# A graph-attention kernel whose first eight edge groups gather rows of x and project them on chip, with twelve gather slots and a rewritten prologue

### What does this kernel compute?

```python
Q_h = (x @ Wq + bq).reshape(N, H, D)
K_h = (x @ Wk + bk).reshape(N, H, D)
V_h = (x @ Wv + bv).reshape(N, H, D)
E = (edge_attr @ We + be).reshape(-1, H, D)
score = K_h[src_idx] * Q_h[dst_idx] / sqrt(D) * E
score = exp(clip(score.sum(-1, keepdims=True), -5.0, 5.0))
wV = segment_sum(V_h[src_idx] * score, dst_idx, N)
Z = segment_sum(score, dst_idx, N)
out = layernorm(x + (wV / (Z + 1e-06)).reshape(N, H * D))
```

### Which lines change?

The first eight groups gather 96-wide rows of x, straight from the input, during the prologue. TensorE transposes them and projects them to K and V, ScalarE copies the results into eight buffers of their own, and the loop reads these for groups 0 to 7. The other 395 groups gather from the K/V table as before, into twelve slots instead of four, so a gather waits for the message multiply of twelve groups earlier. Edge, Q and one-hot buffers keep four slots. In the prologue x has three buffers instead of two, staging out of PSUM is shared by ScalarE (three tiles, two copies) and VectorE (two tiles, two copies) instead of ten copies by ScalarE, Q parts are made and stored by one chunk instead of two, memsets move from GpSimd to VectorE, and ScalarE copies indices twelve groups ahead. The node phase loads x by chunk into three buffers, and y has three buffers, each waiting for its store. The engines' loops over groups have bodies of twelve groups, and the prologue and node phase are unrolled.

```diff
-LOOP_ITERATIONS = GROUPS // SLOTS
 SLOT_GROUPS = [len(range(s, GROUPS, SLOTS)) for s in range(SLOTS)]
+KV_SLOTS = 12
+X_GROUPS = 8
+X_TILES = X_GROUPS * GROUP_TILES
+LOOP_END = GROUPS // KV_SLOTS - 1
+KV_SLOT_GROUPS = [len(range(s, GROUPS, KV_SLOTS)) - (s < X_GROUPS) for s in range(KV_SLOTS)]
+POOL_FIRST = X_GROUPS + KV_SLOTS
+POOL_LOOP = (GROUPS - POOL_FIRST) // KV_SLOTS
 
...
+PART_A = 3
+X_BUFS = 3
+NODE_BUFS = 3
+NODE_HEAD = 112
...
+        x_kv = [sb(f"x_kv{g}", [P, GROUP_TILES, 2 * DIM]) for g in range(X_GROUPS)]
+        x_flip = sb("x_flip", [DIM + 1, GROUP])
+
+
+        idx = [sb(f"idx{s}", [P, GROUP_TILES], int32) for s in range(KV_SLOTS)]
+        kv = [sb(f"kv{s}", [P, GROUP_TILES, 2 * DIM]) for s in range(KV_SLOTS)]
...
+            pool.wait_ge(src_head_ready, 16)
+            for g in range(X_GROUPS):
+                for j in range(GROUP_TILES):
+                    t = GROUP_TILES * g + j
+                    nc.gpsimd.indirect_dma_start(
+                        out=x_kv[g][:, j, DIM:2 * DIM], out_offset=None, in_=x_nodes,
+                        in_offset=bass.IndirectOffsetOnAxis(ap=src_sb[:, t:t + 1], axis=0),
+                    ).then_inc(x_gathered[g], 16)
+                if g == 3:
+                    pool.wait_ge(low_ready, 1)
+                    nc.gpsimd.partition_all_reduce(low[:, 1:2], low[:, 0:1], P, bass.bass_isa.ReduceOp.max
+                                                   ).then_inc(low_all_ready, 1)
+                if g == 5:
+                    pool.wait_ge(low_all_ready, 1)
+                    pool.wait_ge(high_ready, 1)
+                    nc.gpsimd.partition_all_reduce(high[:, 1:2], high[:, 0:1], P, bass.bass_isa.ReduceOp.max
+                                                   ).then_inc(high_all_ready, 1)
...
+                def gather(s):
                     pool.wait_ge(idx_ready, group_count)
-                    if exists(i, u, -4):
-                        pool.wait_ge(msg_ready, done(p, i, u, -4))
-
                     pool.reg_add(group_count, group_count, 1)
                     for j in range(GROUP_TILES):
                         nc.gpsimd.indirect_dma_start(
-                            out=kv[u][:, j, :], out_offset=None, in_=kv_table,
-                            in_offset=bass.IndirectOffsetOnAxis(ap=idx[u][:, j:j + 1], axis=0),
-                        ).then_inc(kv_ready[u], 16)
-
-                all_groups(pool, step, 0, GROUPS - 1)
+                            out=kv[s][:, j, :], out_offset=None, in_=kv_table,
+                            in_offset=bass.IndirectOffsetOnAxis(ap=idx[s][:, j:j + 1], axis=0),
+                        ).then_inc(kv_ready[s], 16)
+
+                for g in range(X_GROUPS, POOL_FIRST):
+                    gather(g % KV_SLOTS)
+                with pool.Fori(0, POOL_LOOP) as i:
+                    for u in range(KV_SLOTS):
+                        pool.wait_ge(msg_ready, p * GROUPS + i * KV_SLOTS + (POOL_FIRST - KV_SLOTS + u + 1))
+                        gather((POOL_FIRST + u) % KV_SLOTS)
+                for g in range(POOL_FIRST + KV_SLOTS * POOL_LOOP, GROUPS):
+                    pool.wait_ge(msg_ready, p * GROUPS + (g - KV_SLOTS + 1))
+                    gather(g % KV_SLOTS)
 
...
                 pool.wait_ge(attn_ready, c + 1)
-                t = bass.ds(CHUNK * c, CHUNK)
-                nc.gpsimd.tensor_tensor(y[:, t, :], attn[h][:, :, :], x_res[:, t, :],
+                pool.wait_ge(residual_ready[h], 32 * (c // NODE_BUFS + 1))
+                if c >= NODE_BUFS:
+                    pool.wait_ge(out_written[h], 32 * (c // NODE_BUFS))
+                nc.gpsimd.tensor_tensor(y[h][:, :, :], attn[c % 2][:, :, :], x_res[h][:, :, :],
...
+            def stage_b(c):
+                h = c % 2
+                dve.wait_ge(table_ps_ready, 2 * c + 2)
+                if c >= 2:
+                    dve.wait_ge(kv_written[h], 16 * (c // 2))
+                nc.vector.tensor_copy(kv_stage[:, h, PART_A:CHUNK, :], banks[:, PART_A:CHUNK, 0:2 * DIM])
+                nc.vector.tensor_copy(q_rest[:, h, PART_A:CHUNK, :], banks[:, PART_A:CHUNK, 2 * DIM:3 * DIM]
+                                      ).then_inc(b_staged, 1)
+
...
-                        dve.wait_ge(kv_ready[u], 64 * slot_uses(0, i, u))
+                        if kv_of(i, u) is kv[u]:
+                            dve.wait_ge(kv_ready[u], 64 * kv_uses(i, u))
+                        else:
+                            dve.wait_ge(x_kv_ready, u + 1)
...
+            def stage_a(c):
+                h = c % 2
+                act.wait_ge(table_ps_ready, 2 * c + 1)
+                if c >= 2:
+                    act.wait_ge(kv_written[h], 16 * (c // 2))
+                    act.wait_ge(q_low_ready, c - 1)
+                nc.scalar.copy(kv_stage[:, h, 0:PART_A, :], banks[:, 0:PART_A, 0:2 * DIM])
+                nc.scalar.copy(q_rest[:, h, 0:PART_A, :], banks[:, 0:PART_A, 2 * DIM:3 * DIM]).then_inc(a_staged, 1)
+
...
+            for c in range(CHUNKS):
+                stage_a(c)
+                high_part(c)
+                if c >= 3:
+                    copy_x_kv(c - 3)
+                middle_part(c)
+                if c >= 2:
+                    copy_flip(c - 2)
+                if c == 3:
+                    act.wait_ge(src_ready, 16)
+                    for g in range(X_GROUPS, POOL_FIRST):
+                        copy_indices(g % KV_SLOTS, g)
+            copy_x_kv(X_GROUPS - 1)
 
...
+                    if exists(i, u) and exists(i, u, KV_SLOTS) and kv_of(i, u) is kv[u]:
+
+                        act.wait_ge(kv_ready[u], 64 * kv_uses(i, u))
+                        copy_indices(u, KV_SLOTS * i + (u + KV_SLOTS))
...
+            def flip_x(g):
+
+                pe.wait_ge(x_gathered[g], 64)
+                if g >= 1:
+                    pe.wait_ge(flip_ready, g)
+                for j in range(GROUP_TILES):
+                    last = nc.tensor.transpose(flip_ps[:, j * P:(j + 1) * P], x_kv[g][:, j, DIM:2 * DIM],
+                                               identity[:, :])
+                last.then_inc(flip_ps_ready, 1)
+
+            def project_x(g):
+
+                pe.wait_ge(flip_ready, g + 1)
+                if g >= 1:
+                    pe.wait_ge(x_kv_ready, g)
+                for j in range(GROUP_TILES):
+                    last = nc.tensor.matmul(x_kv_ps[:, j // 2, j % 2, :], x_flip[:, j * P:(j + 1) * P],
+                                            w_all[:, 0:2 * DIM], start=True, stop=True)
+                last.then_inc(x_kv_ps_ready, 1)
+
+            for c in range(CHUNKS):
+                pe.wait_ge(x_ready[c % X_BUFS], 16 * (c // X_BUFS) + 16)
+                project(c, range(PART_A), a_staged)
+                project(c, range(PART_A, CHUNK), b_staged)
+                if c >= 3:
+                    project_x(c - 3)
+                if c >= 2:
+                    flip_x(c - 2)
+            project_x(X_GROUPS - 1)
...
+            def load_residual(c):
+                h = c % NODE_BUFS
+                if c >= NODE_BUFS:
+                    sp.wait_ge(y_ready, c - NODE_BUFS + 1)
+                t = slice(CHUNK * c, CHUNK * (c + 1))
+                sp.dma_start(x_res[h][0:NODE_HEAD], x_rows[0:NODE_HEAD, t, :]).then_inc(residual_ready[h], 16)
```

More of the change, by code:

```diff
@@ L32, with gnn_resnorm @@
 assert TILES % GROUP_TILES == 0 and NODES % NODE_TILES == 0 and LAST_WINDOW + WINDOW <= NODES_PAD
-def gnn_resnorm(nc, x_tiles, x_rows, edge_tiles, src, dst, first_dst, weights, out):
+def gnn_resnorm(nc, x_tiles, x_nodes, x_rows, edge_tiles, src, dst, first_dst, weights, out):
     fp32 = mybir.dt.float32
@@ L109, in gnn_resnorm @@
         acc = sb("acc", [MSG, NODES_PAD])
-        x_res = node_rows[0:NODE_PARTITIONS]
+        x_res = [sb(f"x_res{h}", [NODE_PARTITIONS, CHUNK, DIM]) for h in range(NODE_BUFS)]
+        y = [sb(f"y{h}", [NODE_PARTITIONS, CHUNK, DIM]) for h in range(NODE_BUFS)]
         z = [sb(f"z{h}", [NODE_PARTITIONS, CHUNK, HEADS]) for h in range(2)]
@@ L147, in gnn_resnorm @@
         q_low_ready = sem("q_low_ready")
-        q_written = sem("q_written")
+        q_written = [sem(f"q_written{h}") for h in range(2)]
+        x_gathered = [sem(f"x_gathered{g}") for g in range(X_GROUPS)]
+        flip_ps_ready = sem("flip_ps_ready")
+        flip_ready = sem("flip_ready")
+        x_kv_ps_ready = sem("x_kv_ps_ready")
+        x_kv_ready = sem("x_kv_ready")
+        ones_ready = sem("ones_ready")
         ids_made = sem("ids_made")
@@ L158, in gnn_resnorm @@
         idx_ready = sem("idx_ready")
-        kv_ready = [sem(f"kv_ready{s}") for s in range(SLOTS)]
+        kv_ready = [sem(f"kv_ready{s}") for s in range(KV_SLOTS)]
         edge_ready = [sem(f"edge_ready{s}") for s in range(SLOTS)]
@@ L190, in gnn_resnorm @@
         y_ready = sem("y_ready")
-        out_written = sem("out_written")
+        residual_ready = [sem(f"residual_ready{h}") for h in range(NODE_BUFS)]
```

(139 more changed lines are left out.)

191 lines of the change are left out of this document (70 added, 121 removed).

### Where does the old version spend its time?

One profiled execution on the slowest core, in us unless ns is written; L12 is line 12 of the kernel. 1 busy time (PEld: TensorE's weight loads), 2 busy tenths in 40 slices (PEclk: granted clock), 3 DMA queues, 4 the chain that ended last, 5 costly groups with the idle time before them and its releaser, 6 DMA issues.

```text
span 2121.2 us, 41833 instructions
## 1 busy us (share of the span) xinstructions
PE 1826.1 (86%) x8210; PEld 1580.0 (74%) x8210; DVE 1223.4 (58%) x3399; ACT 306.6 (14%) x1385; POOL 1553.3 (73%) x1642
## 2 busy tenths in 40 slices
PE   6988888888888888888888888888888888888874
PEld 4877777777777777777777777777777777777763
DVE  5555555555555555555555555555555555555546
ACT  6111111111111111111111111111111111111114
POOL 2777777777777777777777777777777777777772
PEclk8555555555555555555555555555555555555555
DMA  7554454544545454545444454454544545554561
GB/s 254 157 132 133 131 134 131 134 132 132 133 130 134 131 134 132 132 133 131 133 131 134 130 134 133 131 133 131 135 132 132 134 131 133 131 134 130 134 160 50
DMA packets 205419, 285.63 MB, mean 135 GB/s; under 512 B 58816, under 2 KB 137667, under 8 KB 205283
## 3 DMA queue, kind: packets, MB, share of 16 engines
q0 software_dynamic: 77376, 158.57, 29.0%
q1 hardware_dynamic: 128032, 126.94, 21.2%
HBM read 274.28 MB, written 11.00 MB: 134 GB/s over the span
## 4 chain that ended last, share of the span: by engine, by line
POOL 27%; DMA 26%; DVE 23%; issue 16%; DVEq 7%; PE 1%; ACT 1%; POOLq 0%; SPq 0%; ACTq 0%
POOL kv L370 27%; DMA kv<-kv_table,idx 25%; DVE prod L475 5%; DVE score L496 5%; DVE msg L465 5%; DVEq L487 5%; DVE hot_bf L449 3%; DVE acc L491 1%; DVE prod L481 1%; DVEq L449 1%; DVE hot L456 1%; DVE clipped L503 1%; DVEq L491 0%; PE banks L670 0%; DVE stats L556 0%
## 5 line engine op out<-in xcount | busy, mean ns | idle before, releaser
L370 POOL DMA_INDIRECT kv<-kv_table,idx x1612 | 1532.0, 950 | 512.4 <-issue 423.5
L694 PE MATMUL banks<-w_all,edge 97*128 97x96 f32 x3224 | 806.2, 432 | 243.7 <-DVE prod L481 235.9
L694 PEld LDWEIGHTS banks<-w_all,edge 97*128 97x128 f32 x3224 | 717.9, 328 | 289.5 <-issue 208.0
L722 PEld LDWEIGHTS banks<-hot,msg 128*104 128x104 f32 x3224 | 657.5, 294 | 79.3 <-issue 69.8
L722 PE MATMUL banks<-hot,msg 128*104 128x32 f32 x3224 | 594.1, 349 | 1.6 <-DVE msg L465 1.5
L475 DVE TENSOR_TENSOR prod<-kv,banks 128x384 f32<-128x384 f32 x403 | 223.3, 554 | 617.5 <-DMA kv<-kv_table,idx 609.4
L712 PE MATMUL banks<-q_diag,hot_t 128*128 128x384 bf16 x1209 | 465.5, 523 | 3.9
L627 ACT ACTIVATE msg<-clipped 128x32 f32<-128x32 f32 x403 | 92.4, 229 | 1480.0 <-DVE clipped L503 1461.7
L481 DVE TENSOR_TENSOR prod<-prod,banks 128x384 f32<-128x384 f32 x403 | 223.0, 553 | 13.9
L465 DVE TENSOR_TENSOR msg<-kv,msg 128x384 f32<-128x384 f32 x403 | 222.1, 551 | 1.5 <-ACT msg L627 1.5
L496 DVE TENSOR_REDUCE score<-prod 128x32 f32<-128x384 f32 x403 | 220.0, 546 | 0.1
(11 more groups left out here) (48 smaller groups left out, 166.7 us busy)
## 6 DMA issues: line engine op xcount, KB each, us to landing
edge<-in_edge_tiles SPq DMA_DIRECT2D x403, 192.0 KB, 2.6
q_diag<-q_table SPq DMA_DIRECT2D x1612, 18.0 KB
kv<-kv_table,idx POOLq DMA_INDIRECT x1612
kv_table<-kv_stage SPq DMA_DIRECT2D x10, 480.0 KB, 3.5
q_table<-q_parts SPq DMA_DIRECT2D x5, 720.0 KB, 3.2
x_buf<-in_x_tiles SPq DMA_DIRECT2D x10, 240.0 KB, 2.9
node_rows<-in_x_rows SPq DMA_DIRECT2D x1, 2100.0 KB
out_nodes<-y SPq DMA_DIRECT2D x10, 210.0 KB
```

Source lines behind the costliest of these rows:

```text
L370: nc.gpsimd.indirect_dma_start(out=kv[u][:, j, :], out_offset=None, in_=kv_table, in_offset=bass.IndirectOffsetOnAxis(ap=idx[u][:, j:j + 1 ...
L694: last = nc.tensor.matmul(e_ps[b1][:, j * DIM:(j + 1) * DIM], edge[s1][:, j * TILE:(j + 1) * TILE], w_edge, start=True, stop=True)
L722: last = nc.tensor.matmul(sum_ps[b1], msg[b1][:, j, :], hot[slot(u, -1)][:, j, :], start=(j == 0), stop=(j == GROUP_TILES - 1))
```

### What were the times without the change?

| what | before |
|---|---|
| time, median of 3 runs | 2121.27 us (2119.82 to 2121.4) |
| span of the profiled execution | 2121.2 us |
| GpSimd busy | 1553.3 us (73%) |
| TensorE matmul busy | 1826.1 us (86%) |
| VectorE busy | 1223.4 us (58%) |
| ScalarE busy | 306.6 us (14%) |
| granted TensorE clock | 0.5 of full speed in nearly all of the span |

### Faster or slower?

The kernel now needs 0.87% less time.

The kernel after takes 2,102.6 us (2,101.79 to 2,104.58) against 2,121.34 us of the kernel before on the same chip: ratio 0.9913, with a 95% interval of 0.9899 to 0.9927. It is 18.7 us faster. The forecast was 44 us, and 2,102.6 lies above its range. The profiled execution has a span of 2,100.1 us. The table takes one profiled execution of each kernel; their spans differ by 21.1 us, the medians by 18.7.

A forecast was written before the change was run, and what follows sets the result against it. GpSimd's gathers, one every 1.25 us, were taken to bound the main loop. Start 54, loop 1,971 and end 50 sum to 2,075 us; 2 us for prologue handshakes make 2,077, 8 in 10 between 2,064 and 2,097 us.

The forecast's parts named there:

- the start of the loop: Prologue: 32 x gathers and projection chunk nine delay the main loop's first gather to near 54 us from 46.5, 7.5 us.
- The other side's argument: Prologue: TensorE and ScalarE work in one order, 9 us a chunk, last table store near 100 us; time 2,125 us.
- the loop at 1.2475 us a gather: Main loop: 1,580 gathers at the median and usual 0.30 us gap take 1,971 us instead of 2,023.
- slips that twelve slots hide: Main loop: about 12 us saved, besides 40 us for the 32 gathers taken off.
- The end: Behind the last gather: what follows falls from 51.5 to about 50 us.
- 3.2 us "issue" piece: End of the kernel: read as the wait for the one large residual load, 3.2 us, which goes away.
- stores of the three y buffers: End of the kernel: three y buffers waiting for stores may return 1 or 2 us.

The follow-up runs named there:

- the run with the relay overlapped: Kernel after with four Q buffers, each engine staging a chunk before the previous chunk's later Q parts, x groups kept: 2,096.32 us, ratio 0.9874 to before.

### Why was the prediction right in its direction and wrong in its size?

**The main cause of the gain: 32 of 1,612 gathers left the loop.** The prediction said that GpSimd's gathers bound the loop, one every 1.25 us, and TensorE does not. That held. From the start of the first gather to that of the last the loop took 2,022.0 us before and 1,984.4 after, 37.6 us less for 32 gathers fewer, which at 1.255 us each are 40 us. With the eight x groups (those that gather rows of x and project them on chip) taken out of the kernel after, and all else kept, the loop took 2,019.5 us and the kernel 2,134.32, slower than before: the rest of the change, taken together, costs time. By the Trainium skill, "Perfetto Trace Analysis", section "What 'DMA-bound' means", one kind of DMA-bound kernel is bound on the DMA sequencer, whose track is solid with slices that are descriptor generation and not data movement; the trace agrees, with 946 ns slices, 0.30 us apart, while the DMA engines are busy half of the time.

The sum was 54 us to the start of the loop, 1,971 for the loop and 50 behind it, and 2 for handshakes. The trace has 65.5, 1,984.4 and 50.2 us. So the start is 11.5 us and the loop 13.4 us longer than forecast, and either one without the other would have left the time inside the range.

**First step that failed: the start of the loop, forecast at 54 us and measured at 65.5.** I took the new prologue to be as fast as the old one and charged only the x work. It is the other way round: with all x work taken out, the rewritten prologue still starts the gathers at 61.7 us against 46.5 before, 15.2 of the 19.0 us, and the x work adds 3.8, net of a lower TensorE clock in the run without it. The other side's argument, that the projection chunks would take 9 us each, was right in its direction: the table stores are (61.8 - 11.6) / 9 = 5.6 us apart, where they were 3.6 before, but for the most part not through the x work that it named. Two causes inside the prologue are shown:

- Q is split into three bf16 parts, which have two buffers, and the first part of a chunk waits for the store of two chunks earlier. With four buffers alone the start fell from 65.5 to 60.0 us and the kernel took 2,096.94 us, in one run.
- The making of these parts is a relay (ScalarE, VectorE, ScalarE, VectorE, 0.6 to 0.7 us each) that stands whole between the copying of one chunk out of PSUM and the next, since VectorE now copies as well. With four Q buffers and the copying taken ahead of the relay's second half, the prologue without x work started the gathers at 55.1 us instead of 61.7. VectorE's window arithmetic still costs 3.5 and 2.0 us there, by the distance of the stores. With four Q buffers and VectorE's window arithmetic and clearing of the accumulator moved behind the relay, where nothing hides them, the start of the kernel with x groups went from 60.0 back to 65.7 us.

The reordering alone, with two Q buffers, was not run, so the 6.6 us are for both together. What keeps that prologue at 55.1 us against 46.5 before is shown only as to the window arithmetic; the rest stays open. With x work in place both together give 2,096.32 us, a ratio of 0.9874, hardly more than the four buffers alone. By the chain of waits of that run, 5.8 us in which GpSimd does nothing ahead of its first all-reduce then hold up the x groups, and a projection at TensorE's lower clock adds 2.4 us; no run took either away. The Trainium skill, "Perfetto Trace Analysis", section "Matmuls", says that independent groups of matmuls should rotate through different PSUM banks so that evacuation overlaps the next group; here every chunk projects into the same five banks and waits for its copies, so a late copy stops TensorE. No run here gave a chunk banks of its own.

**Second step that failed: the loop at 1.2475 us a gather, with "about 12 us for slips that twelve slots hide".** The mean step went from 1.2551 to 1.2567 us. Of the 13.4 us, 7 were never slips: I took the usual gap as 0.30 us, but the row that I read it from has 88.7 us over 291 gaps, 0.305, and 1,580 times 0.947 + 0.305 is 1,978 us. Another 5.6 us are gathers that take 0.3 us longer while compute catches up, which the prediction did not have and the last section describes. No gather of the steady loop waited for a slot, before or after: the idle time ahead of none is over 0.32 us. Without x groups the step was 1.2536, 2.4 us less over the loop, and most of that goes with the loop body and not with the slots: between 500 and 2,000 us one gather in each turn is long, 0.999 us on average before and 1.052 in that run, and a turn now has twelve groups instead of four.

What twelve slots do is another thing, which the prediction left out. With four slots, and four groups in a loop body, in place of twelve GpSimd stood for 27.2 us at the start, waiting while the eight x groups were computed, and the kernel took 2,138.97 us, slower than before; 11 us of that are a slower step, with a long gather in every turn. The slots are needed once.

**The end, forecast at 50 us behind the last gather.** It was measured at 50.2 us from the start of that gather and 49.3 from its end, as the forecast counts. The number is near, and its reasons were wrong. I read a 3.2 us "issue" piece ahead of the first node chunk as the wait for the large residual load; with small loads it is 3.94 us. The gain came ahead of the node phase: the last accumulation starts 8.2 us after the last gather starts, where it was 10.4 us before. In the node phase GpSimd now waits 12.8 us in seven pieces for stores of the three y buffers, not 1 or 2, where before it waited 14.6 us in eight pieces for VectorE, and the phase as a whole takes 42 us as before. That the number came out near is luck.

### What carries over to other kernels?

Work taken off a loop that is bound by its issue rate is worth its count times its step, and no more. Take the step from a mean over many gaps: a few ns too little in a gap were 7 us over 1,580 gathers. Price buffers by what they let run ahead, not by the mean gap. A rewritten prologue has to be priced step by step like a loop: follow one chunk through its engines in the timeline and ask which instruction stands between one chunk's copies out of PSUM and the next. Idle time of an engine inside such a relay can hide a side job; the same job one instruction later delays every chunk.

### What did the runs show of the hardware?

**Gathers that take 0.3 us longer beside compute that catches up.** While compute of the kernel after catches up with the gathers it runs at 4.15 us a group, and from 65.5 to 251.8 us the mean gather step is 186.3 / 144 = 1.294 us, against 1.255 from there to 499.0. The timeline of that stretch, with L528 the message multiply of VectorE, which reads two SBUF tiles:

```profile
102.42 0.55 DVE L528 TENSOR_TENSOR msg<-x_kv,msg 128x384 f32<-128x384 f32 x1
102.52 1.27 POOL L395 DMA_INDIRECT kv<-kv_table,idx  x1 [0.30 <-issue]
...
119.01 0.55 DVE L528 TENSOR_TENSOR msg<-kv,msg 128x384 f32<-128x384 f32 x1
119.10 1.28 POOL L395 DMA_INDIRECT kv<-kv_table,idx  x1 [0.30 <-issue]
...
139.74 0.61 DVE L528 TENSOR_TENSOR msg<-kv,msg 128x384 f32<-128x384 f32 x1
139.76 0.95 POOL L395 DMA_INDIRECT kv<-kv_table,idx  x1 [0.30 <-issue]
```

The start of the gather decides which of the two is held up. The 18 gathers of this stretch that start 0.033 to 0.162 us after the multiply take 1.21 to 1.34 us, and every one ends 1.37 us after the multiply's start. The eight that start 0.020 to 0.031 us after it, as the last pair, take their usual 0.95 us, and then the multiply is the longer one, 0.61 or 0.62 us instead of 0.55. The Trainium skill, "SBUF — State Buffer", section "Who interferes with whom", says that such an instruction contends with a GpSimd instruction that reads SBUF. The trace agrees, as one of the two is held up each time that a gather starts in the 0.162 us behind the multiply's start; what of the gather reads SBUF no run here shows. It costs (1.294 - 1.255) x 144 = 5.6 us.

**A stand ahead of the first all-reduce.** GpSimd ends its sixteenth x gather at 25.8 us and begins the all-reduce at 32.5, though its input was done at 20.0 us; two instructions that change GpSimd's configuration stand at 25.8 and 25.9. Before, GpSimd had nothing to do there and the stand could not be seen. The Trainium skill, "GPSIMD Engine Reference", section "2.1 Instruction dispatch", says that the first call of a freshly loaded kernel pays a load of about 6 us that no instruction of the profile shows; the trace agrees, with 6.7 us here, and 5.8 us in the run with the relay overlapped.

**A chunk's projection at either clock.** Ten matmuls of one chunk (97 x 128 by 97 x 288, fp32) took 4.80 us while TensorE was granted 0.50 of full speed, the 1.2 GHz level, and 2.43 us at 1.00, the 2.4 GHz level, in the same trace, that of the kernel with the relay overlapped. In the prologues of this case the clock went between the two levels several times, so two prologues are not to be compared without it.
